# A four-layer network on one Trainium2 core: the first three steps of layer two's attention ahead of its experts

## The chip, the cores and the metric

The kernel runs on one core of a Trainium2 chip. The time is device microseconds, from one launch to its end, the median of several runs. TensorE, VectorE, ScalarE and GpSimd each work through an instruction list of their own; SyncE only issues DMAs. Semaphores tie the lists together: an instruction waits until a counter has reached a constant.

## The reference

Four layers work on x of 4 x 512 tokens and 128 channels. Layer L computes `xn = layernorm(x)`, `s = attention_L(xn)`, `g = silu(experts_L(xn))`, and `x = x + s * g`. The two halves of a layer both start from the same xn and meet in the product. The first layer's attention is a retention, the third's a gated recurrence. What matters here is the second layer (index 1):

```python
q, k, v = split(xn @ in_proj.T)                     # 16 heads of 8 channels
p = softmax(q @ k.T / sqrt(8) + causal_mask)        # 512 x 512 for each head
s = (p @ v) @ out_proj.T
top_g, top_i = top_k(softmax(xn @ gate_w + gate_b), 2)   # 8 experts, 2 for each token
out = sum_e comb[e] * (relu(xn @ W1[e] + b1[e]) @ W2[e] + b2[e])
```

The fourth layer (index 3) has a causal attention of the same shapes, and experts without a nonlinearity.

## The kernel before

The program is written by hand, engine by engine: each engine's list is a sequence of calls, and their order in the body of that engine is the order of its work. The functions exist once for each engine (`attend_tensor`, `attend_vector`, and so on). SyncE's list is a queue in which a waiting DMA holds all that stand behind it.

Layer two (run 0 of the attention) goes as follows. Norm and routing give, for each of 2048 tokens, two slots in a table in device memory that is sorted by expert and padded to 40 tiles of 128 rows. GpSimd's `send_rows` (L792, issue at L803) writes the tokens there by 2 x 16 indirect DMAs, 128 tokens each. Meanwhile `project_tensor` (L1249) makes q, k and v of the four sequences; VectorE splits q and k into three bf16 parts (L1448 to L1461), and `project_sync` (L1143) stores them in device memory as q_rows and k_rows, six DMAs for a sequence. After that come the experts (`experts1_*`, L1641 to L1775): SyncE loads the rows of ten groups of four tiles (L1651) in two passes of five. TensorE transposes a group (L1675), loads the expert numbers of the pass's 20 tiles into registers, once in a pass (`experts_of`, L1656), and multiplies with W1 and W2 (L1684, L1691). ScalarE copies the transposed rows and the weights of the tile's expert (L1743, L1748) and applies relu (L1761); VectorE adds the two biases (L1725, L1719). GpSimd stores each group (L1770), and ten stores count `rows_stored[1]` up to 160. ScalarE ends its part by waiting for these 160, because the attention's buffer `prob` lies on the experts' buffers in SBUF (L1620, L1763).

Then comes the attention (`attend_*`), as a pipeline of steps over 16 groups; a group is four heads of one sequence, and slot = group mod 4 of the buffers `stack_q` and `stack_k`. `first_stacks_sync` (L1176) loads the four slots of sequence 0, two DMAs each (L1171). Step t does

- A, for group t: masked scores into banks 0 to 2 (eleven fills, L1283 to L1291), and VectorE's maxima (L1475, eleven);
- M, for group t - 1: GpSimd splits the maxima in three parts (L1234 to L1242), TensorE turns them (L1353), ScalarE copies them (L1551), and SyncE moves them into `stack_q` (L1201);
- B, for group t - 2: scores again, less the maximum, in banks 4 to 6 (ten units, L1311 to L1333), ScalarE's exponentials (L1564), and the products with the values (L1360) in bank 7;
- O, for group t - 3: the rest of those products, transposed back (L1390) and divided (L1487, L1490).

So step 0 has only A, step 1 A and M, step 2 A, M and B, and step 3 all four. From step 3 on the list is a loop of three turns of four steps, then the rest. In steps 1 to 11 GpSimd also fetches the experts' results back, three indirect DMAs a step (`fetch_rows`, L807, issue at L813). Layer four (run 1) uses the same functions with no experts between.

The weights for the experts of layer three are loaded by five lines of SyncE's body (L2212 to L2217) between the loads of the slots and the attention; a line ahead of them waits for `rows_stored[1]` at 160:

```python
            project_sync(sp, 0)
            experts1_sync(sp)
            first_stacks_sync(sp, 0)
...
            sp.wait_ge(rows_stored[1], 160)
            sp.dma_start(gru_all, a["gru"]).then_inc(f2_weights, 16)
...
            attend_sync(sp, 0, all_steps(sp, 0))
```

They are used first by the shared expert of layer three (L1970), which waits for all of them.

## Time and profile before

| | |
|---|---|
| median of 3 runs | 1054.42 us (1050.68 to 1055.22) |
| the profiled execution's own time | 1054.25 us |
| its span | 1052.6 us |
| TensorE busy | 782.4 us, 74% of the span |
| VectorE, ScalarE, GpSimd busy | 62%, 42%, 29% |
| mean granted clock of TensorE | 0.837 of full speed |
| DMA | 82.42 MB, 78 GB/s over the span |

The span runs from the first to the last instruction. The profile shows one execution; a share of busy time is a mean over stages with different limits, so the chain of waits, which is followed back from the last instruction, and the timelines of single engines tell more of one stage. Waits are inferred from semaphores.

### The profile page before, as it was taken

Reading aid. Unit: us, or ns where it says so; the run is one execution under the profiler, and the core shown is the slowest. Engines: PE = TensorE matmul, PEld = TensorE weight load, DVE = VectorE, ACT = ScalarE, POOL = GpSimd, SP = SyncE. Lnnn points to the kernel's source line nnn. Section 1 sums busy time; section 2 is a strip of 40 time slices with the busy share of each in tenths; the row PEclk is TensorE's granted clock in tenths of the full one; section 3 lists DMA queues with packets and bytes.
Section 4 is the critical chain, followed back from the end, with each engine's and each line's share of the span. In section 5 each row is a group of like instructions: output and inputs, shape, how many; then the busy total and the mean of one; then the engine's idle time right before and its main releaser. Section 6 shows DMA issues by size and latency. Waiting matters only on the chain.

```text
span 1052.6 us, 19028 instructions
## 1 busy us (share of the span) xinstructions
PE 782.4 (74%) x6304; PEld 521.6 (50%) x6305; DVE 653.0 (62%) x1135; ACT 446.7 (42%) x954; POOL 310.3 (29%) x450
## 2 busy tenths in 40 slices
PE   3868877245078997999976556879744799999985
PEld 3446544242078974555545336756433565555442
DVE  3612566857324356888854642455796978888678
ACT  3212222240044634777765103342244127777753
POOL 2511544327601013543101471176511111111001
PEclk9889999658579896999985777985675959999998
DMA  9943000003613325332100014221420552222001
GB/s 335 320 134 121 18 15 11 9 16 135 204 41 98 72 80 108 81 79 67 37 1 1 28 50 140 69 61 27 123 61 15 179 133 57 54 56 52 2 1 40
DMA packets 72305, 82.42 MB, mean 78 GB/s; under 512 B 9664, under 2 KB 55872, under 8 KB 72000
## 3 DMA queue, kind: packets, MB, share of 16 engines
q1 hardware_dynamic: 64736, 64.22, 21.3%
q0 software_dynamic: 7520, 17.58, 5.7%
q8 instruction: 27, 0.44, 0.2%
q14 instruction: 22, 0.18, 0.1%
HBM read 47.30 MB, written 34.08 MB: 77 GB/s over the span
## 4 chain that ended last, share of the span: by engine, by line
PE 50%; DVE 18%; issue 10%; POOL 8%; ACT 7%; DMA 4%; SPq 2%; ACTq 1%; DVEq 0%; POOLq 0%
POOL rows_in L803 7%; PE banks L1360 7%; PE banks L1311 5%; PE banks L1684 4%; PE banks L1283 3%; PE banks L1691 3%; PE banks L628 2%; PE banks L889 2%; PE banks L2126 2%; PE banks L1390 2%; ACT arena L1564 2%; PE banks L373 2%; PE banks L1827 2%; PE banks L1820 2%; PE banks L1288 2%
## 5 line engine op out<-in xcount | busy, mean ns | idle before, releaser
L1475 DVE TENSOR_REDUCE arena<-banks 128x1 f32<-128x384 f32 (+3 forms) x352 | 207.5, 636 | 48.9 <-PE banks L1291 45.8
L1564 ACT ACTIVATE arena<-banks 128x512 f32<-128x512 f32 x320 | 178.1, 596 | 77.3 <-PE banks L1333 76.7
L1283 PE MATMUL banks<-arena 56*128 56x384 bf16 (+3 forms) x512 | 131.0, 321 | 2.9 <-DVE arena L1475 1.2
L1311 PE MATMUL banks<-arena 56*128 56x384 bf16 (+3 forms) x512 | 118.9, 304 | 13.1 <-DMA arena<-arena 6.8
L803 POOL DMA_INDIRECT rows_in<-xn,slots x80 | 83.0, 1038 | 79.1 <-DVE slots L756 39.6
L1288 PE MATMUL banks<-masks 64*128 64x128 bf16 (+2 forms) x352 | 90.4, 257 | 0.0
L813 POOL DMA_INDIRECT arena<-rows_out,slots x80 | 81.8, 1023 | 22.3 <-issue 22.0
L1360 PE MATMUL banks<-arena 128*9 128x512 f32 (+3 forms) x1024 | 86.8, 434 | 0.0
L1333 PE MATMUL banks<-masks 64*128 64x256 bf16 (+1 forms) x320 | 79.6, 249 | 0.0
L1311 PEld LDWEIGHTS banks<-arena 56*128 56x128 bf16 x512 | 38.8, 94 | 77.5 <-ACT arena L1564 54.1
L1291 PE MATMUL banks<-masks 64*128 64x64 bf16 (+2 forms) x352 | 73.9, 210 | 0.0
L1725 DVE TENSOR_TENSOR arena<-banks,arena 128x512 f32<-128x512 f32 x40 | 27.7, 693 | 73.0 <-PE banks L1684 73.0
L1330 PE MATMUL banks<-masks 64*128 64x128 bf16 (+1 forms) x320 | 67.0, 209 | 0.0
L1234 POOL CAST arena<-arena 128x16 bf16<-128x16 f32 x32 | 6.3, 198 | 189.6 <-DVE arena L1475 189.6
L1684 PE MATMUL banks<-arena 128*128 128x128 f32 x320 | 46.7, 295 | 13.3 <-ACT arena L1748 6.8
L1684 PEld LDWEIGHTS banks<-arena 128*128 128x128 f32 x320 | 43.3, 211 | 14.0 <-ACT arena L1748 7.0
L1283 PEld LDWEIGHTS banks<-arena 56*128 56x128 bf16 x512 | 41.7, 99 | 14.2 <-DVE arena L1475 8.1
L245 POOL TENSOR_TENSOR rstd<-var,minus_half 128x4 f32<-128x4 f32 x16 | 18.0, 1127 | 102.0 <-DVE var L180 102.0
L253 PE MATMUL banks<-const,xn 128*128 128x128 f32 x64 | 17.6, 433 | 39.2 <-ACT xn L218 24.9
L1691 PE MATMUL banks<-arena 128*128 x320 | 41.9, 276 | 0.0
L1291 PEld LDWEIGHTS banks<-masks 64*128 64x128 bf16 x352 | 35.9, 102 | 11.3 <-issue 6.1
L1748 ACT ACTIVATE arena<-arena 128x512 f32 x40 | 24.3, 618 | 39.4 <-issue 39.4
(291 smaller groups left out, 1757.3 us busy)
## 6 DMA issues: line engine op xcount, KB each, us to landing
arena<-q_rows SPq DMA_DIRECT2D x32, 224.0 KB
arena<-k_rows SPq DMA_DIRECT2D x32, 224.0 KB
rows_out<-arena POOLq DMA_DIRECT2D x22, 256.0 KB, 3.1
arena<-in_L_ffn_W SPq DMA_DIRECT2D x16, 256.0 KB, 3.3
rows_in<-zeros SPq DMA_DIRECT2D x1, 3072.0 KB, 18.3
q_rows<-arena SPq DMA_DIRECT2D x8, 384.0 KB, 2.4
k_rows<-arena SPq DMA_DIRECT2D x8, 384.0 KB, 3.6
arena<-rows_in SPq DMA_DIRECT2D x12, 256.0 KB, 3.1
```

Source lines behind the costliest of these rows:

```text
L803: pool.indirect_dma_start(out=rows_in[layer], out_offset=bass.IndirectOffsetOnAxis(ap=slots[:, k, t:t + 1].bitcast(U32), axis=0), in_=xn[: ...
L813: pool.indirect_dma_start(out=fetched[layer][:, k, t, :], out_offset=None, in_=rows_out[layer], in_offset=bass.IndirectOffsetOnAxis(ap=slo ...
L1283: pe.matmul(banks[:, bank, g * length:(g + 1) * length], stack_q[rows_at, h, qt * P:(qt + 1) * P], stack_k[rows_at, h, 0:length], start=(g ...
L1288: pe.matmul(blocks[:, :, length - P:length], ident_half[half, 0, :], later_half[half, 0, 0:heads, :], start=False, stop=False)
L1291: pe.matmul(blocks[:, :, length - P // 2:length], ident_half[half, 1, :], later_half[half, 1, 0:heads, P // 2:P], start=False, stop=True). ...
L1311: pe.matmul(banks[:, bank, col:col + SEQ - kt * P], stack_k[rows_at, h, kt * P:(kt + 1) * P], stack_q[rows_at, h, kt * P:SEQ], start=start ...
L1333: pe.matmul(blocks, ident_half[half, 1, :], earlier_half[half, 1, 0:count, :], start=False, stop=True)\
L1360: ins = pe.matmul(banks[32 * e:32 * e + D1 + 1, 7, kt * P:SEQ], v_now[:, slot, kt, e, :], prob[:, e, col:col + SEQ - kt * P], start=(kt == ...
L1475: dve.tensor_reduce(neg_max[:, st.t % 2, qt, first:first + heads], banks[:, bank, 0:heads * length].rearrange("p (g l) -> p g l", g=heads) ...
L1564: act.activation(to, scores, ACT.Exp).then_inc(at_exp, 1)
L1684: ins = pe.matmul(banks[:, 1 + k % 4, c * P:(c + 1) * P], w1_now[:, k % 4, c * P:(c + 1) * P], rowsT[:, k // 4 % 2, k % 4, :], start=True, ...
L1691: ins = pe.matmul(banks[:, 5 + k // 4 % 2, (k % 4) * D:(k % 4 + 1) * D], hidT[:, k % 4, c * P:(c + 1) * P], w2_all[:, bass.ds(experts[k], ...
```

## The change

Layer two's steps 0, 1 and 2 of the attention move ahead of its experts on every engine; the rest of the steps stays behind them. SyncE loads the four slots straight behind the stores of q and k, moves step 1's maxima, and only then goes into the loop that loads the experts' rows. The buffers follow: step 2's exponentials in `prob` must live through the experts, so the experts' buffers lie behind `prob`; bank 7 holds a sum over the experts, so every transpose goes to bank 0; the loaded rows lie in `xn`, not in `squares`. The five weight loads for layer three move into SyncE's step 16, behind the move of that step's maxima. TensorE enters the experts after all of step 2's maxima, exponentials and copied maxima. ScalarE's wait for 160 at the end of its experts stays.

```diff
-        def all_steps(eng, run):
...
-            for t in range(3):
+        FIRST_STEPS = 3
...
+        def first_steps(run, first=0, end=FIRST_STEPS):
+            for t in range(first, end):
                 yield Step(t, None, run)
...
+        def later_steps(eng, run):
             with eng.Fori(0, 3) as i:
...
                 yield Step(t, None, run)
...
+        def all_steps(eng, run):
+            yield from first_steps(run)
+            yield from later_steps(eng, run)
...
                         .then_inc(at_max_moved, 16)
+                if run == 0 and t == GROUPS:
+                    layer2_weights_sync(sp)
...
+        def layer2_weights_sync(sp):
...
+            sp.wait_ge(rows_stored[1], 160)
+            sp.dma_start(gru_all, a["gru"]).then_inc(f2_weights, 16)
+            sp.dma_start(wgu_all, a["L2_gu"]).then_inc(f2_weights, 16)
+            for n in range(2):
+                sp.dma_start(wd_all[n * 64:(n + 1) * 64], a["L2_ffn_Wd"].rearrange("e f d -> f e d")).then_inc(f2_weights, 16)
+            sp.dma_start(shared_w, a["L2_shared"]).then_inc(f2_weights, 16)
+            sp.dma_start(shared_d, a["L2_ffn_Sd"].rearrange("(c p) d -> p c d", p=P)).then_inc(f2_weights, 16)
...
-        def attend_gpsimd(pool, run, fetches):
+        def attend_gpsimd(pool, run, steps, fetches):
             OWN = 4
...
-            for t in range(GROUPS + 3):
+            for t in steps:
                 st = Step(t, None, run)
...
-            dve.memset(banks[:, 7, :], 0.0).then_inc(at_sums_zero, 1)
...
             for st in steps:
+                if st.t == 0:
+                    dve.memset(banks[:, 7, :], 0.0).then_inc(at_sums_zero, 1)
                 if st.has["A"]:
...
-        f1 = Region(prob_at, LATE)
-        rows4 = squares.rearrange("p (n j) d -> p n j d", n=4)
+        f1 = Region(prob_at + 4 * 1280, LATE)
+        rows4 = xn.rearrange("p (n j) d -> p n j d", n=4)
         rowsT = f1("rowsT", [P, 2, 4, P])
...
-            pe.wait_ge(at_biased, BATCH + 2)
...
-            pe.sem_inc(f1_turned, 4)
+            pe.wait_ge(at_max, NF * FIRST_STEPS)
+            pe.wait_ge(at_exp, NU * (FIRST_STEPS - 2))
+            pe.wait_ge(at_max_rows, FIRST_STEPS - 1)
             pe.wait_ge(f1_weights, 16 * 5)
...
                     for j in range(4):
-                        ins = pe.transpose(banks[:, (0, 7)[n % 2], j * P:(j + 1) * P], rows4[:, n % 4, j, :], C["ident"])
+                        ins = pe.transpose(banks[:, 0, j * P:(j + 1) * P], rows4[:, n % 4, j, :], C["ident"])
                     ins.then_inc(f1_turned, 1)
...
                     act.wait_ge(f1_turned, GROUPS1 * i + n + 5)
-                    act.activation(rowsT[:, n % 2, :, :].rearrange("p j s -> p (j s)"), banks[:, (0, 7)[n % 2], :], ACT.Copy)\
+                    act.activation(rowsT[:, n % 2, :, :].rearrange("p j s -> p (j s)"), banks[:, 0, :], ACT.Copy)\
                         .then_inc(f1_rowsT, 1)
...
             project_sync(sp, 0)
+            first_stacks_sync(sp, 0)
+            attend_sync(sp, 0, first_steps(0, 0, 2))
             experts1_sync(sp)
-            first_stacks_sync(sp, 0)
...
-            sp.wait_ge(rows_stored[1], 160)
-            sp.dma_start(gru_all, a["gru"]).then_inc(f2_weights, 16)
-            sp.dma_start(wgu_all, a["L2_gu"]).then_inc(f2_weights, 16)
-            for n in range(2):
-                sp.dma_start(wd_all[n * 64:(n + 1) * 64], a["L2_ffn_Wd"].rearrange("e f d -> f e d")).then_inc(f2_weights, 16)
-            sp.dma_start(shared_w, a["L2_shared"]).then_inc(f2_weights, 16)
-            sp.dma_start(shared_d, a["L2_ffn_Sd"].rearrange("(c p) d -> p c d", p=P)).then_inc(f2_weights, 16)
-            attend_sync(sp, 0, all_steps(sp, 0))
+            attend_sync(sp, 0, first_steps(0, 2, 3))
+            attend_sync(sp, 0, later_steps(sp, 0))
             experts2_sync(sp)
...
             project_gpsimd(pool, 0)
+            attend_gpsimd(pool, 0, range(FIRST_STEPS), iter(()))
             experts1_gpsimd(pool)
-            attend_gpsimd(pool, 0, fetch_rows(pool, 1, 10))
+            attend_gpsimd(pool, 0, range(FIRST_STEPS, GROUPS + 3), fetch_rows(pool, 1, 10))
             norm_gpsimd(pool, 2)
...
             project_gpsimd(pool, 1)
-            attend_gpsimd(pool, 1, iter(()))
+            attend_gpsimd(pool, 1, range(GROUPS + 3), iter(()))
             experts3_gate_gpsimd(pool)
...
             project_scalar(act, 0)
+            attend_scalar(act, 0, first_steps(0))
             experts1_scalar(act)
-            attend_scalar(act, 0, all_steps(act, 0))
+            attend_scalar(act, 0, later_steps(act, 0))
             project_out_scalar(act, 0)
...
             project_vector(dve, step, 0)
+            attend_vector(dve, step, 0, first_steps(0))
             experts1_vector(dve)
-            attend_vector(dve, step, 0, all_steps(dve, 0))
+            attend_vector(dve, step, 0, later_steps(dve, 0))
             mix_vector(dve, step, 1, lambda b: attention_s(dve, 0, b))
...
             project_tensor(pe, 0)
+            pe.sem_inc(f1_turned, 4)
+            attend_tensor(pe, 0, first_steps(0))
             experts1_tensor(pe)
-            attend_tensor(pe, 0, all_steps(pe, 0))
+            attend_tensor(pe, 0, later_steps(pe, 0))
             project_out_tensor(pe, 0)
```

The places at which instructions move, first on TensorE, between the projection's loop and the experts (L1251 is the loop, L1675 the transposes of loaded rows, L1656 the register loads). Before:

```order
L1251 REGISTER_ALU
L1251 COMPARE_AND_BRANCH
L1667 UNCONDITIONAL_BRANCH
L1667 ISA
L1675 MATMUL banks<-const,squares 128x128 x4
L1656 ISA
L1656 TENSOR_LOAD tile_expert
L1656 ISA x40
```

The experts follow the projection at once. With the change (L1302 to L1310 are fills, L1379 the products of exponentials and values, L1694 the transposes):

```order
L1270 COMPARE_AND_BRANCH
L1302 MATMUL banks<-arena 128x128 x4
L1307 MATMUL banks<-masks 128x512
L1310 MATMUL banks<-masks 128x4x64
...
L1379 MATMUL banks<-arena 9x384 x4
L1379 MATMUL banks<-arena 9x128 x4
L1686 UNCONDITIONAL_BRANCH
L1686 ISA
L1694 MATMUL banks<-const,xn 128x128 x4
L1675 ISA
L1675 TENSOR_LOAD tile_expert
L1675 ISA x40
```

Steps 0 to 2, from the first fill to step 2's products, now stand between the projection's loop and the transposes. On SyncE, from the last store of k to the first moves of maxima (L1162 stores, L1651 rows, L1171 slots, L1201 moves). Before:

```order
L1162 DMA k_rows<-arena 128x512
L1645 UNCONDITIONAL_BRANCH
L1645 ISA
L1651 ISA
L1651 DMA squares<-rows_in 128x4x128
...
L1171 DMA arena<-q_rows 56x4x512
L1171 DMA arena<-k_rows 56x4x512
L2212 DMA arena<-in_gru 128x780
L2213 DMA arena<-in_L_gu 128x2048
L2215 DMA arena<-in_L_ffn_Wd 64x16x128 x2
L2216 DMA arena<-in_L_shared 128x512
L2217 DMA arena<-in_L_ffn_Sd 128x2x128
L1201 DMA arena<-arena 3x4x512 x2
```

The rows come first, then the slots, the weights, and the moves of steps 1 and 2. With the change (L1169, L1670, L1178 and L1208 for the same four):

```order
L1169 DMA k_rows<-arena 128x512
L1178 DMA arena<-q_rows 56x4x512
L1178 DMA arena<-k_rows 56x4x512
...
L1208 DMA arena<-arena 3x4x512
L1664 UNCONDITIONAL_BRANCH
L1664 ISA
L1670 ISA
L1670 DMA xn<-rows_in 128x4x128
...
L1208 DMA arena<-arena 3x4x512 x2
L1216 DMA arena<-in_gru 128x780
L1217 DMA arena<-in_L_gu 128x2048
```

The slots' eight loads and one move stand ahead of the rows, and the weights behind the last two moves, those of steps 15 and 16.

## Rows read from the trace of the kernel before

**Rows 1.** Timeline of TensorE, layer two's start: start us, us, engine, line, operation, idle before.

```profile
256.28 1.05 PE L1263 MATMUL banks<-arena 128*128 128x128 f32 x8
...
289.18 1.11 PE L1675 MATMUL banks<-const,squares 128*128 128x128 f32 x4 [31.84 <-DMA squares<-rows_in]
...
296.84 3.78 PE L1684 MATMUL banks<-arena 128*128 128x128 f32 x16 [6.55 <-issue]
```

**Rows 2.** Timeline of GpSimd, the sends of layer two.

```profile
271.57 1.68 POOL L803 DMA_INDIRECT rows_in<-xn,slots  x1 [0.30 <-issue]
...
283.69 0.96 POOL L803 DMA_INDIRECT rows_in<-xn,slots  x1 [0.30 <-issue]
```

**Rows 3.** Timeline of SyncE's DMA queue, before and after the experts.

```profile
274.61 2.13 SPq L1162 DMA_DIRECT2D k_rows<-arena  x3
...
286.26 4.59 SPq L1651 DMA_DIRECT2D squares<-rows_in  x5
...
389.67 0.36 SPq L2212 DMA_DIRECT2D arena<-in_gru  x1
...
399.20 13.68 SPq L1201 DMA_DIRECT2D arena<-arena  x2
```

**Rows 4.** Busy time, clock and DMA in stretches of 2 us.

```profile
core 0: us, PE busy (x) PEld busy (x) DVE busy (x) ACT busy (x) POOL busy (x), PEclk, DMA share, GB/s
...
276.00:278.00 2.00, 0.00 (x0) 0.00 (x0) 0.00 (x0) 0.00 (x0) 1.60 (x2) 0.50 0.97 312
...
280.00:282.00 2.00, 0.00 (x0) 0.00 (x0) 0.00 (x0) 0.00 (x0) 1.70 (x2) 0.50 0.19 66
...
344.00:346.00 2.00, 1.41 (x6) 1.41 (x7) 0.00 (x0) 1.03 (x2) 0.00 (x0) 0.50 0.99 188
```

**Rows 5.** The same by stage: experts' pass one; their end to step 3; fourth layer.

```profile
296.84:337.80 40.96, 40.96 (x340) 40.66 (x340) 17.29 (x38) 22.87 (x40) 3.12 (x4) 0.93 0.18 53
...
386.23:416.26 30.03, 21.79 (x183) 12.52 (x184) 19.60 (x34) 6.80 (x12) 8.71 (x17) 0.66 0.58 120
...
846.41:870.51 24.10, 23.49 (x182) 13.98 (x183) 19.84 (x34) 7.93 (x13) 2.06 (x10) 0.60 0.45 108
```

**Rows 6.** Timelines of SyncE, TensorE and VectorE, fourth layer's attention, steps 0 to 2.

```profile
840.50 0.64 SPq L1171 DMA_DIRECT2D arena<-q_rows  x1
...
858.69 8.59 SPq L1201 DMA_DIRECT2D arena<-arena  x2
...
846.41 0.60 PE L1283 MATMUL banks<-arena 56*128 56x128 bf16 x4 [0.39 <-DVE logits L675]
...
870.51 0.39 PE L1283 MATMUL banks<-arena 56*128 56x128 bf16 x4
...
868.08 2.53 DVE L1475 TENSOR_REDUCE arena<-banks 128x1 f32<-128x512 f32 x4 [0.85 <-PE banks L1291]
```

**Rows 7.** Timelines of VectorE, TensorE and ScalarE, experts' end to step 3.

```profile
385.29 0.88 DVE L1719 TENSOR_TENSOR arena<-banks,arena 128x128 f32<-128x128 f32 x4 [2.13 <-PE banks L1691]
...
386.23 0.39 PE L1283 MATMUL banks<-arena 56*128 56x128 bf16 x4 [1.10 <-DVE arena L1719]
...
407.12 0.61 PE L1311 MATMUL banks<-arena 56*128 56x512 bf16 x1 [6.84 <-DMA arena<-arena]
...
416.26 0.39 PE L1311 MATMUL banks<-arena 56*128 56x512 bf16 x1
...
418.47 0.32 PE L1311 MATMUL banks<-arena 56*128 56x384 bf16 x1
...
416.86 1.09 ACT L1564 ACTIVATE arena<-banks 128x512 f32<-128x512 f32 x2 [1.10 <-PE banks L1333]
```

**Rows 8.** Timeline of ScalarE, start of the experts' pass two.

```profile
342.36 0.63 ACT L1748 ACTIVATE arena<-arena 128x512 f32 x1 [6.30 <-issue]
```

**Rows 9.** Timelines of SyncE and TensorE: last moves, and the shared expert.

```profile
521.32 8.64 SPq L1201 DMA_DIRECT2D arena<-arena  x2
...
582.96 4.96 PE L1970 MATMUL banks<-xnT,arena 128*128 x8
```

## The prediction

> **What bounds the kernel now.** I read the page first: of all lines, its chain of waits names a GpSimd one first, the sends of the rows to the experts' buffer (L803). So I went to TensorE in order of time around layer two. There is one hole of 31.84 us: the projection ends at 257.33 (256.28 + 1.05), and the next matmul, the experts' first transpose, starts at 289.18, released by the load of the rows [rows 1]. GpSimd fills that hole: 32 sends, the last from 283.69 to 284.65 [rows 2]. After that, SyncE's queue loads the rows, from 286.26 [rows 3]. Once the stores of q and k are through, the sends leave most of the DMA engines unused: 0.19 of them are busy from 280 to 282 [rows 4].
>
> Then I read the other end of the experts. TensorE begins attention's step 0 at 386.23, straight after the last bias addition [rows 7]. It does steps 0, 1 and 2, with a hole of 6.84 us ahead of step 2 that the moving of the row maxima ends (the releaser is a DMA). Step 3 begins at 416.26 [rows 7]. SyncE shows why the move was late: the five weight loads for layer three wait for the last store of the experts and go out at 389.67, and the move of step 1, which stands behind them, leaves only at 399.20 [rows 3]. So from the experts' end to step 3 it is 416.26 - 386.23 = **30.03 us**, on the path, and TensorE has 21.79 us of work in it [rows 5].
>
> **The change, part by part.** The time of step 3's start decides; behind it the order of work is the same but for the weight loads. I work out when step 3 starts, as S + a sum, where S is the start of step 0.
>
> *Start of step 0.* SyncE issues its last store of q and k within 274.61 + 2.13 = 276.74 [rows 3]. Now the eight stack loads (224 KB each) come next there, not the ten loads of rows. Step 0 needs only slot 0's pair, 448 KB. The stores keep DMA at 0.97 until about 280 [rows 4]. Stack loads alone saturate the engines at 188 GB/s, from 344 to 346 [rows 4], so slot 0 takes 459/188 = 2.4 us, and 2.9 us if the sends keep their 0.19. That gives S = 280 + 2.9 = 283. The fourth layer's attention has the same order of stores and loads: first stack load at 840.50, step 0 running at 846.41 [rows 6], thus 5.9 us or less, and 276.8 + 5.9 = 282.7. Bounds: 280.5 (nothing queues ahead) and 286 (sends and loads take the engines half and half). I take **S = 283**, the value nearest to the fourth layer's rows.
>
> *Steps 0 to 2 in the hole.* The fourth layer runs them without a stall: 846.41 to 870.51, 24.1 us, at a mean granted clock of 0.60 [rows 5, 6]; here it will be low at first too, as it is at the experts' start behind the hole. The experts wait for VectorE's last maximum of step 2: 868.08 + 2.53 = 870.61 [rows 6], so **24.2**. Before, with the hole taken out, the same three steps took 30.03 - 6.84 = 23.2; that is the lower end.
>
> *From there to the experts' first matrix products.* Transposing the first rows and loading the experts' numbers into registers took 296.84 - 289.18 = **7.7** on TensorE [rows 1]. It is not hidden now either. ScalarE and VectorE load theirs too. In the hole they did so ahead of time, now they start after step 2. ScalarE took 6.30 before its first weight copy in pass two [rows 8] and starts 0.6 us before TensorE does; so it stays just under TensorE's. Upper end: +1.
>
> *The rows' loads.* SyncE issues them behind the move of step 1. In the fourth layer that goes out at 858.69, which is 12.3 us after S [rows 6], so at 295 here. Five issues and a landing take 5 us, so the rows are there by 300 and are wanted at 283 + 24.2 = 307. Hidden, with 7 us to spare. For the same reason the sends may slip by 14 us without harm: the slow ones take 1.68 us where the others take 0.96 [rows 2], and if the last seven were all slow that would be 5 us.
>
> *The experts.* Unchanged: 386.23 - 296.84 = **89.4** [rows 1, 7]. Using bank 0 for every transpose costs nothing, since TensorE already waits for the copy of one before it issues the next but one. The buffer of the rows moves from one tile to another of the same size.
>
> *Step 3 behind the experts.* Here is a new wait. ScalarE must still see all ten stores done before it goes on; SyncE waited for the same count until 389.67 [rows 3], 3.4 us after TensorE's 386.23. Steps 0 and 1 need no exponential, so it cost nothing; step 3 needs ScalarE 0.6 us after its start (416.86 against 416.26) and TensorE needs the first result 2.2 us in, at 418.47 [rows 7]. Now it comes at 3.4 + 0.6 = 4.0. GpSimd's split of the maxima is held by the same stores. TensorE loses 1.8 to 2.2; bounds 0 (caught up within the step) and 3.5. I take **2.0**.
>
> *The weights of layer three.* Moved behind the last move, at about 529.96 [rows 9] less the gain. Before, they went out from 389.67, and the move that stood behind them had landed by 407.12 [rows 3, 7]: 17.5 us at most. The first user is the shared expert at 582.96 [rows 9], which leaves 35 us to spare. I cost it at nothing; the 53 us of layer norm and routing in between hide it, and without them it would be up to 17.5.
>
> *Sum.* Step 3's effective start was 416.26 and becomes 283 + 24.2 + 7.7 + 89.4 + 2.0 = 406.3. The gain is **10.0 us**. The profiled execution took 1054.25 us, so 1044.2; the median of the runs, 1054.42, is 0.17 above it, which I leave out.
>
> A rule to weigh. Stack loads and sends stand in different queues; alone, the sends use 0.19 of the engines [rows 4]. The Trainium skill, "DMA: Bandwidth & Descriptors", section "Queues, rings and completion order", says that each DMA engine takes turns between the queues that have work, packet by packet. By that rule, with equal packets, slot 0 takes twice its 2.4 us, S becomes 285 and the sum 1046.
>
> **The rivals.**
> 1. *The gap is too full.* The four slots' loads do not land one after the other but together: 1.8 MB at 188 GB/s is 9.8 us, S = 290, or 292 with the sends beside them. Then the gain is 1 to 3: 1051 to 1053, no change. From S = 288 on the gain is under 5.3. Against it: in the fourth layer step 0 ran at 846.41 while the later loads were still moving. Chance 0.10. The milder form, sends and loads sharing half and half, gives 1046; chance 0.08, still faster.
> 2. *Step 3 pays more.* TensorE waits at its start, loses the full clock and does steps 3 and 4 at the lower level. By the two kinds of steps 0 to 2 (24.1 against 23.2) this is under 1 us for a step, with the 3.5 above 1047. Chance 0.07.
> 3. *Slower.* The experts' pass one begins from the lower clock, after three steps that ran mostly at 1.2 GHz, and stays there. At full clock the pass is 40.96 us with TensorE busy throughout, mean clock 0.93 [rows 5]; wholly at the half clock it is about 35 us longer (40.96 x 0.93 / 0.5 = 76), so 1079. It decides from 15 us on: from there the run is over 1059. For it: the clock does fall while attention's first steps keep TensorE busy. Against it: both passes began at the half clock after a hole before, and the mean of 0.93 shows that it rose within 6 us. Chance 0.05.
> 4. *The change doesn't do what it says.* If SyncE were held ahead of the rows' loads until step 2 ends (its wait for the copied maxima), load and landing come after it: 3.3 us, 1047.5. Chance 0.02.
>
> **How the numbers follow.** My forecast has 0.68: **1044.2**, its own range 1038.5 to 1050 (below: S 2.5 sooner, no wait in step 3, 1.0 less for the steps; above: S 3 later, 1.5 more for step 3, 1 more for the registers). About 0.5%, 5.3 us, is what a measurement of this kernel can tell from no change. Faster by more: forecast, the milder form of rival 1 and rivals 2 and 4, 0.85, less 0.03 for their tails: 0.82. Within it: rival 1 and tails, 0.12. Slower: rival 3 and 0.01 for what I do not see, 0.06. The range reaches one us into rival 1: 1038.5 to 1051.
>
> **What would show it.** Right: TensorE's fills start at 282 to 286 and step 2 ends 24 us later; the first expert product at about 314.9, 18 us later than before; the last bias addition ends at about 404; step 3 starts straight behind it, and ScalarE's first exponential there some 3.4 us later; no hole ahead of step 2; the weights issued near 520, and the shared expert not waiting for them. Wrong: a start of the fills at 288 or later (rival 1); the span from first expert product to the last bias addition over 92 us, with the granted clock near 0.5 well past the pass's start (rival 3); a hole of more than 5 us in step 3 (rival 2); TensorE waiting for the rows' load after step 2 (rival 4).

## The result, and the profile after

The changed kernel takes **1048.22 us** in the median of 8 runs (1046.72 to 1050.45), the kernel before 1054.24 us in the runs beside it (8 runs, 1050.68 to 1056.35). The ratio is 0.9946, 95% interval 0.9928 to 0.9964. The gain is 6.0 us; the forecast was 10.0 (1044.2 us) with a range of 1038.5 to 1051. The profiled execution took 1050.45 us, its span is 1048.8 us.

First TensorE, in order of time, the timeline of the changed kernel (columns as in [rows 1]). L637 is the routing of a layer, L1302 and L1330 are the fills of A and B, L1372 the transposes of a step's maxima, L1694 the transposes of the experts' rows, L1703 the experts' first product, L1989 the shared expert.

```profile
233.39 0.80 PE L637 MATMUL banks<-picks,const 128*128 128x128 f32 x2 [4.27 <-DVE picks L693]
...
285.52 0.60 PE L1302 MATMUL banks<-arena 56*128 56x128 bf16 x4 [26.14 <-DMA arena<-k_rows]
...
310.27 0.66 PE L1694 MATMUL banks<-const,xn 128*128 128x128 f32 x4 [0.27 <-DVE arena L1494]
318.20 2.07 PE L1703 MATMUL banks<-arena 128*128 128x128 f32 x8 [7.28 <-ACT arena L1767]
...
407.14 0.38 PE L1330 MATMUL banks<-arena 56*128 56x512 bf16 x1 [1.38 <-DVE arena L1738]
...
411.19 0.60 PE L1330 MATMUL banks<-arena 56*128 56x512 bf16 x1 [1.69 <-ACT arena L1583]
...
412.62 0.59 PE L1372 MATMUL banks<-masks,arena 128*12 128x128 bf16 x4
...
421.57 0.39 PE L1372 MATMUL banks<-masks,arena 128*12 128x128 bf16 x4
...
575.79 1.22 PE L637 MATMUL banks<-picks,const 128*128 128x256 f32 x2 [6.21 <-DVE picks L693]
...
577.66 2.77 PE L1989 MATMUL banks<-xnT,arena 128*128 x3
```

The hole of 31.84 us of [rows 1] has become one of 26.14 us, ended by the load of slot 0, and then one of 7.28 us between the transposes and the first product, ended by ScalarE's last copy of weights. The hole of 6.84 us of [rows 7] is gone; the step that now comes first behind the experts, step 3, has a new one of 1.69 us. The shared expert does not wait for its weights.

The other engines' timelines at the same places, SyncE's queue first (L1169 stores, L1178 slots, L1670 rows, L1216 the first of the weights; L1780 is relu, L1583 the exponentials, L1253 GpSimd's split of the maxima):

```profile
276.63 2.21 SPq L1169 DMA_DIRECT2D k_rows<-arena  x3
278.94 1.23 SPq L1178 DMA_DIRECT2D arena<-q_rows  x1
...
299.14 1.10 SPq L1670 DMA_DIRECT2D xn<-rows_in  x2
...
524.26 0.42 SPq L1216 DMA_DIRECT2D arena<-in_gru  x1
...
410.62 0.20 POOL L1253 CAST arena<-arena 128x16 bf16<-128x16 f32 x1 [2.35 <-DMA rows_out<-arena]
...
307.50 2.53 DVE L1494 TENSOR_REDUCE arena<-banks 128x1 f32<-128x512 f32 x4 [0.85 <-PE banks L1310]
...
405.92 0.88 DVE L1738 TENSOR_TENSOR arena<-banks,arena 128x128 f32<-128x128 f32 x4 [2.13 <-PE banks L1710]
...
315.54 0.63 ACT L1767 ACTIVATE arena<-arena 128x512 f32 x1 [6.11 <-issue]
...
410.54 1.58 ACT L1583 ACTIVATE arena<-banks 128x512 f32<-128x512 f32 x3 [6.08 <-DMA rows_out<-arena]
```

Two rows answer to [rows 8] and to the forecast's new wait. ScalarE's 6.11 us "issue" ahead of the first weight copy are its register loads, which now stand behind step 2. Its first exponential of step 3 comes at 410.54, released by the experts' last store, 3.40 us after TensorE's 407.14. The forecast had 3.4. TensorE goes on at 411.19, 4.05 us after its start, where the forecast had the first result at 4.0. The rows' loads went out at 299.14, 11 us before the transposes that need them. ScalarE's copies ended TensorE's wait in the kernel before too, in pass two, 2.2 us behind the row of [rows 8]:

```profile
344.60 3.78 PE L1684 MATMUL banks<-arena 128*128 128x128 f32 x16 [6.79 <-ACT arena L1748]
```

Busy time by stage, of the changed kernel (columns as in [rows 4]): attention's steps 0 to 2, the experts' pass one up to the first product of pass two, step 3.

```profile
285.52:310.03 24.51, 23.86 (x182) 14.09 (x182) 19.46 (x33) 6.85 (x12) 3.98 (x15) 0.59 0.41 100
318.20:365.71 47.51, 40.45 (x340) 40.14 (x341) 17.88 (x40) 25.36 (x46) 3.87 (x5) 0.93 0.24 66
407.14:418.79 11.65, 9.96 (x115) 5.31 (x115) 6.58 (x13) 6.33 (x12) 4.97 (x10) 0.85 0.14 41
```

**One stretch for all comparisons.** From layer two's routing to layer three's (the first matmul of L637 in each) the profile of before takes 349.08 us (232.01 to 581.09) and that of the changed kernel 342.40 (233.39 to 575.79): 6.7 us less. The kernel before ends the stretch with this row:

```profile
581.09 1.22 PE L637 MATMUL banks<-picks,const 128*128 128x256 f32 x2 [6.21 <-DVE picks L693]
```

All that the change touches lies in it. Outside of it the changed kernel's profile is 1.4 us later ahead of the routing and loses another 1.1 in layer three's experts; the last experiment shows that these come and go.

A second profile of the kernel before, in the last experiment, has only 341.98 us in the stretch, 7.1 less than the first. So one profile of each kernel does not show a gain; that rests on the medians. The table below compares with the first profile, from which the forecast was made. That profile's execution (1054.25 us) lies at the median of its kernel; the changed kernel's (1050.45) is the slowest of its eight.

Four terms were forecast for the path up to step 3's start, and one behind it:

| term | forecast | measured | how measured |
|---|---|---|---|
| start of step 0, on the clock of before | 283 | 284.1 | 285.52 less 233.39 - 232.01 |
| steps 0 to 2, to VectorE's last maximum | 24.2 | 24.5 | 307.50 + 2.53 - 285.52 |
| from there to the first expert product | 7.7 | 8.2 | 318.20 - 310.03 |
| experts | 89.4 | 88.9 | 407.14 - 318.20 |
| what step 3 pays for its wait | 2.0 | 3.4 | below |

For the last: with a steady step of 8.37 us, step 3's transposes came 2.69 us after the step's start before (418.95 - 416.26) and the next step's 8.37 later. Now these are 412.62 - 407.14 = 5.48 and 421.57 - 412.62 = 8.95, together 3.4 more.

The misses add up to 2.8 us. Another 0.45 is lost between step 16's transposes and the output projection: 18.68 us against 18.23, where four transposes ran at 1.09 us against 0.64. 10.0 - 2.8 - 0.45 is 6.7, the gain of the stretch against the first profile of before.

### The profile page after: what moved, and what is told of

Same layout as the page of the kernel before. It is cut to its first block, busy times and chain, and to the rows that moved or that the text cites. A ratio compares the mean times of both kernels' runs of the same rounds, so it can differ in the third digit from the quotient of the medians.

```text
span 1048.8 us, 19029 instructions
## 1 busy us (share of the span) xinstructions
PE 789.9 (75%) x6304; PEld 525.6 (50%) x6305; DVE 653.3 (62%) x1135; ACT 446.2 (43%) x954; POOL 310.5 (30%) x450
## 4 chain that ended last, share of the span: by engine, by line
PE 52%; DVE 21%; issue 9%; ACT 7%; POOL 5%; DMA 3%; ACTq 1%; SPq 1%; DVEq 0%; POOLq 0%
PE banks L1379 7%; PE banks L1330 5%; POOL rows_in L803 4%; PE banks L1302 4%; PE banks L1703 4%; PE banks L1710 3%; PE banks L628 2%; PE banks L1409 2%; PE banks L889 2%; PE banks L2145 2%; ACT arena L1583 2%; PE banks L373 2%; PE banks L1307 2%; PE banks L1846 2%; PE banks L1839 2%
## 5 line engine op out<-in xcount | busy, mean ns | idle before, releaser
L1583 ACT ACTIVATE arena<-banks 128x512 f32<-128x512 f32 x320 | 178.0, 596 | 76.5 <-PE banks L1352 69.5
L1302 PE MATMUL banks<-arena 56*128 56x384 bf16 (+3 forms) x512 | 133.8, 327 | 27.2 <-DMA arena<-k_rows 26.1
L1330 PE MATMUL banks<-arena 56*128 56x384 bf16 (+3 forms) x512 | 120.1, 307 | 9.2 <-ACT arena L1583 7.1
L1379 PE MATMUL banks<-arena 128*9 128x512 f32 (+3 forms) x1024 | 86.8, 434 | 0.0
L1330 PEld LDWEIGHTS banks<-arena 56*128 56x128 bf16 x512 | 39.0, 94 | 73.5 <-ACT arena L1583 55.4
L1310 PE MATMUL banks<-masks 64*128 64x64 bf16 (+2 forms) x352 | 75.1, 213 | 0.0
L1302 PEld LDWEIGHTS banks<-arena 56*128 56x128 bf16 x512 | 42.5, 100 | 38.1 <-DMA arena<-k_rows 26.3
L1253 POOL CAST arena<-arena 128x16 bf16<-128x16 f32 x32 | 6.3, 196 | 178.9 <-DVE arena L1494 176.5
L1703 PE MATMUL banks<-arena 128*128 128x128 f32 x320 | 45.7, 291 | 14.3 <-ACT arena L1767 14.3
L1703 PEld LDWEIGHTS banks<-arena 128*128 128x128 f32 x320 | 42.2, 207 | 14.8 <-ACT arena L1767 14.8
L253 PE MATMUL banks<-const,xn 128*128 128x128 f32 x64 | 17.7, 432 | 39.1 <-ACT xn L218 24.9
L1570 ACT ACTIVATE arena<-banks 12x512 bf16<-12x512 f32 x32 | 18.3, 571 | 63.1 <-PE banks L1372 63.1
L1310 PEld LDWEIGHTS banks<-masks 64*128 64x128 bf16 x352 | 36.7, 104 | 12.6 <-issue 7.9
```

The source lines that it names most:

```text
L1302: pe.matmul(banks[:, bank, g * length:(g + 1) * length], stack_q[rows_at, h, qt * P:(qt + 1) * P], stack_k[rows_at, h, 0:length], start=(g ...
L1310: pe.matmul(blocks[:, :, length - P // 2:length], ident_half[half, 1, :], later_half[half, 1, 0:heads, P // 2:P], start=False, stop=True). ...
L1330: pe.matmul(banks[:, bank, col:col + SEQ - kt * P], stack_k[rows_at, h, kt * P:(kt + 1) * P], stack_q[rows_at, h, kt * P:SEQ], start=start ...
L1379: ins = pe.matmul(banks[32 * e:32 * e + D1 + 1, 7, kt * P:SEQ], v_now[:, slot, kt, e, :], prob[:, e, col:col + SEQ - kt * P], start=(kt == ...
L1583: act.activation(to, scores, ACT.Exp).then_inc(at_exp, 1)
L1703: ins = pe.matmul(banks[:, 1 + k % 4, c * P:(c + 1) * P], w1_now[:, k % 4, c * P:(c + 1) * P], rowsT[:, k // 4 % 2, k % 4, :], start=True, ...
```

## The experiments

My theory after the result was that the two halves of the change do different things. The weights' move removes the hole of 6.84 us. The steps' move takes three steps off the path behind the experts, and puts nearly as much on it ahead of them: the late slots, the register loads and step 3's wait. Each of these should come off by itself. The rivals: the steps' move is the gain and the weights are hidden either way; or the costs hide behind one another.

All times are medians, each beside runs of the kernel before on the same chip; "stretch" is the one defined above, from one profile of each kernel; by the first two rows it can differ by 7 us for the same kernel.

| kernel | us (runs) | before beside it | ratio, 95% | stretch |
|---|---|---|---|---|
| before | 1054.24 (8) | | | 349.08 |
| before, once more | 1050.5 (1) | 1053.88 | | 341.98 |
| the change | 1048.22 (8) | 1054.24 | 0.9946 (0.9928 to 0.9964) | 342.40 |
| weights only | 1049.4 (8) | 1055.83 | 0.9938 (0.9914 to 0.9962) | 342.63 |
| steps only | 1058.89 (12) | 1055.83 | 1.0033 (1.0014 to 1.0052) | 352.34 |
| no store waits | 1045.76 (6) | 1055.83 | 0.9904 (0.9875 to 0.9933) | 339.40 |
| no wait of ScalarE | 1047.09 (1) | 1053.88 | | 340.26 |
| slots early | 1042.49 (6) | 1055.83 | 0.9874 (0.9845 to 0.9902) | 335.55 |
| registers ahead | 1037.82 (5) | 1053.88 | 0.9844 (0.9829 to 0.9859) | 330.03 |
| all three | 1035.48 (5) | 1053.88 | 0.9825 (0.9806 to 0.9845) | 327.06 |
| all three, one line moved | 1030.53 (6) | 1055.51 | 0.9764 (0.9737 to 0.9792) | 323.31 |

### Weights only

The kernel before, with nothing changed but the place of the five weight loads:

```diff
                         .then_inc(at_max_moved, 16)
+                if run == 0 and t == GROUPS:
+                    layer2_weights_sync(sp)
...
             first_stacks_sync(sp, 0)
-            sp.wait_ge(rows_stored[1], 160)
-            sp.dma_start(gru_all, a["gru"]).then_inc(f2_weights, 16)
...
             attend_sync(sp, 0, all_steps(sp, 0))
```

> The kernel before, with only the five weight loads of layer three moved into step 16. Theory A (the gain is made of two parts, and the hole of 6.84 us ahead of step 2 is the larger one): the move of step 1 goes out as soon as the maxima are copied, the hole shrinks to under 1 us, and the time is 1047 to 1048.5, as good as the whole change. Rival (filling the hole ahead of the experts is what pays, and the late move only filled time that was lost anyway): the hole stays above 4 us, and the time is 1052 or more.

Measured: 1049.4 us, 0.9 above the range expected, ratio 0.9938. Timelines of TensorE and SyncE, the start of step 0, that of step 2, and the moves of steps 1 and 2:

```profile
387.71 0.39 PE L1295 MATMUL banks<-arena 56*128 56x128 bf16 x4 [1.10 <-DVE arena L1731]
...
401.63 0.61 PE L1323 MATMUL banks<-arena 56*128 56x512 bf16 x1
...
399.17 8.61 SPq L1201 DMA_DIRECT2D arena<-arena  x2
```

Step 2's row has no idle time before it: steps 0 and 1 take 13.92 us, against 20.89 in [rows 7]. That the move waited in SyncE's queue behind the weights is shown. This half alone gains as much as the whole change, as far as can be told: the two intervals overlap almost wholly.

### Steps only

The changed kernel with the five loads put back between the experts and the attention:

```diff
-                if run == 0 and t == GROUPS:
-                    layer2_weights_sync(sp)
...
             attend_sync(sp, 0, first_steps(0, 2, 3))
+            layer2_weights_sync(sp)
             attend_sync(sp, 0, later_steps(sp, 0))
```

> The changed kernel with the weight loads back ahead of step 3 on SyncE. Theory A: the load of the next slot and the move of step 3 stand behind the weights and the wait for the stores; step 4 then waits for them 7 to 10 us, and the time is 1055 to 1058: moving the steps alone gives nothing. Rival (the weights' place is worth little once the steps are ahead, since step 3 waits for the same stores anyway): 1048 to 1050.

Measured: 1058.89 us, slower than before and 0.9 above the range expected. Timelines of TensorE and SyncE, then two stretches of 10 us:

```profile
411.46 0.59 PE L1370 MATMUL banks<-masks,arena 128*12 128x128 bf16 x4
...
426.34 0.60 PE L1328 MATMUL banks<-arena 56*128 56x512 bf16 x1 [7.17 <-DMA arena<-arena]
...
431.95 0.59 PE L1370 MATMUL banks<-masks,arena 128*12 128x128 bf16 x4
...
417.13 0.84 SPq L1208 DMA_DIRECT2D arena<-arena  x1
```

```profile
410.00:420.00 10.00, 9.15 (x83) 4.37 (x83) 5.22 (x10) 5.69 (x11) 4.01 (x8) 0.66 1.10 258
420.00:430.00 10.00, 3.57 (x26) 1.60 (x28) 1.35 (x2) 1.20 (x2) 0.82 (x4) 0.68 0.73 146
```

The hole is back, 7.17 us, now ahead of step 4: the next move behind the weights is step 3's. It costs more there. From step 3's transposes to step 4's it is 20.49 us where a steady step takes 8.37; beyond the hole that is 5 us, at a granted clock of 0.66 to 0.68. So moving the steps alone buys a worse place for the same hole.

### No store waits, and no wait of ScalarE

The changed kernel without ScalarE's wait for the ten stores; in the first of the two GpSimd doesn't wait for the tenth store either before it splits the maxima, and its loop over the stores is written out for that.

```diff
-            act.wait_ge(rows_stored[1], 160)
...
+                if group < GROUPS1 * PASSES[1] - 1:
                     pool.wait_ge(rows_stored[1], 16 * group + 16)
```

> The changed kernel without ScalarE's wait for the ten stores at the end of the experts, and with GpSimd going on to step 3 without waiting for the tenth store. Theory A (step 3 lost 3.3 us to this wait, 11.65 us against 8.37 of step 4): step 3 takes 8.4 to 9.2 us, the time is 1045 to 1046. Rival (step 3 is long because TensorE falls to the lower clock and the loop starts empty, whoever is waited for): step 3 stays above 10.5 us, and the time is within 1 us of the changed kernel.

> The changed kernel without ScalarE's wait for the ten stores; GpSimd still waits for the last one before it splits step 2's maxima. The run without either wait had step 3's transposes of the maxima 2.9 us after the step's start, the changed kernel 5.5. Theory A (ScalarE's wait was the one TensorE saw first, GpSimd's comes behind it): the hole of 1.7 us in step 3 goes, yet the transposes come late, at 4 to 5.5, so 0.5 to 2.5 us of the 3.2 come back, 1046 to 1048. Rival B (GpSimd's wait is hidden): all 3.2 come back, transposes at 2.9.

Measured: 1045.76 us without both, 1047.09 in the one run without ScalarE's. TensorE's timeline of the first, step 3's start and the transposes of steps 3 and 4:

```profile
408.10 0.38 PE L1330 MATMUL banks<-arena 56*128 56x512 bf16 x1 [1.38 <-DVE arena L1738]
...
411.00 0.39 PE L1372 MATMUL banks<-masks,arena 128*12 128x128 bf16 x4
...
419.38 0.39 PE L1372 MATMUL banks<-masks,arena 128*12 128x128 bf16 x4
```

and of the second:

```profile
407.06 0.38 PE L1330 MATMUL banks<-arena 56*128 56x512 bf16 x1 [1.37 <-DVE arena L1738]
...
411.91 0.39 PE L1372 MATMUL banks<-masks,arena 128*12 128x128 bf16 x4 [1.89 <-POOL arena L1261]
...
419.95 0.39 PE L1372 MATMUL banks<-masks,arena 128*12 128x128 bf16 x4
```

From the step's start to step 4's transposes: 14.43 us in the changed kernel, 12.89 without ScalarE's wait, 11.28 without both, and 11.06 before. So all of the 3.4 us but 0.2 goes with the two waits, about half at each removal. What goes with ScalarE's wait is not the wait alone: in both runs the fills and transposes of step 3 stay at 0.39 us and less, where the changed kernel has 0.60. The run with the registers ahead, below, tells the two apart. When ScalarE's wait is gone, TensorE stops a little further on at GpSimd's, which the releaser names (L1261 is the last of the five instructions that split the maxima).

### Slots early

The slots' eight loads put behind the stores of the third sequence instead of the fourth, as in layer four:

```diff
-                if run == 1 and b == 2:
+                if b == 2:
                     first_stacks_sync(sp, run)
...
             project_sync(sp, 0)
-            first_stacks_sync(sp, 0)
```

> The changed kernel with the loads of the four slots behind the third sequence's stores of q and k instead of the fourth's, as the fourth layer has it. Theory A (step 0's start is set by slot 0's load, which queues behind the fourth sequence's stores): TensorE's first fill starts 6 to 8 us sooner, at about 21 us after the projection's last matmul instead of 26.1, and with it the rows' turn; time 1041 to 1043. Rival (GpSimd, busy with the sends until 286.65 of the changed kernel's trace, then holds the split of step 1's maxima): the start moves, but step 1's turn of the maxima waits, and the gain is under 3 us: 1045 to 1048.

Measured: 1042.49 us. Timelines of SyncE and TensorE:

```profile
273.05 1.11 SPq L1178 DMA_DIRECT2D arena<-q_rows  x1
...
279.55 0.60 PE L1302 MATMUL banks<-arena 56*128 56x128 bf16 x4 [19.31 <-DMA arena<-k_rows]
```

The loads go out 5.9 us sooner than in the changed kernel and the fills begin 6.0 us sooner (6.8 counted from the routing). The stretch is 6.85 us shorter. From the first issue to the first fill it takes 6.5 us here and 6.6 there. The start of step 0 is on the path with its whole length.

### Registers ahead

The changed kernel, with pass one's expert numbers loaded into registers while TensorE, ScalarE and VectorE wait for the slots:

```diff
             pe.sem_inc(f1_turned, 4)
+            pe.wait_ge(route_slots, 2)
+            ahead = experts_of(pe, 1, 0, 4 * GROUPS1)
             attend_tensor(pe, 0, first_steps(0))
-            experts1_tensor(pe)
+            experts1_tensor(pe, ahead)
...
-                experts = experts_of(pe, 1, 4 * GROUPS1 * i, 4 * GROUPS1)
+                experts = ahead if i == 0 else experts_of(pe, 1, 4 * GROUPS1 * i, 4 * GROUPS1)
```

and the same for the two other engines (VectorE without the wait). The loop over the two passes is written out on all three for this.

> The changed kernel, but TensorE, ScalarE and VectorE load the twenty expert numbers of pass one before attention's step 0, in the gap in which they wait for the slots, and no longer behind step 2. Theory A (the forecast's term of 7.7 us is the register loads, on the path, and the gap would hide them): after step 2's last maximum only the four transposes, ScalarE's copy of them and four weight copies stand before the first expert product, 3 to 3.5 us where the changed kernel's profile has 8.2; so 4.5 to 5 us sooner, 1043 to 1044.5 on a chip where the changed kernel takes 1048 to 1049. Rival B (what follows step 2 is not the register loads but the wait for the rows or the weights of the experts): the first product still comes 8 us after the last maximum, no change against the changed kernel. Rival C (the loads ahead delay step 0 as much as they save): the first fill or the first maximum comes 4 us or more later.

Measured: 1037.82 us, about 10 below the changed kernel, twice what I expected. Timelines of TensorE, VectorE and ScalarE, and pass one as a stage:

```profile
308.16 0.66 PE L1693 MATMUL banks<-const,xn 128*128 128x128 f32 x4
309.50 0.71 PE L1702 MATMUL banks<-arena 128*128 128x128 f32 x4 [0.69 <-ACT arena L1760]
...
395.13 0.38 PE L1330 MATMUL banks<-arena 56*128 56x512 bf16 x1 [1.45 <-DVE arena L1737]
...
399.13 0.39 PE L1330 MATMUL banks<-arena 56*128 56x512 bf16 x1 [1.64 <-ACT arena L1583]
...
400.10 0.39 PE L1372 MATMUL banks<-masks,arena 128*12 128x128 bf16 x4
...
408.41 0.39 PE L1372 MATMUL banks<-masks,arena 128*12 128x128 bf16 x4
...
305.57 2.54 DVE L1494 TENSOR_REDUCE arena<-banks 128x1 f32<-128x512 f32 x4 [0.85 <-PE banks L1310]
...
307.39 0.62 ACT L1765 ACTIVATE arena<-arena 128x512 f32 x1
```

```profile
309.50:354.25 44.75, 38.32 (x340) 38.05 (x341) 17.88 (x40) 26.82 (x48) 3.87 (x5) 0.96 0.28 77
```

Three things came together. From the last maximum (305.57 + 2.54 = 308.11) to the first product it is 1.4 us, not 8.2: ScalarE has its numbers and copies the first weights at 307.39, before step 2 ends, which I had put behind it. Pass one is 2.8 us shorter, of which 2.1 are TensorE's same 340 matmuls taking 38.32 us instead of 40.45; most of the rest is a shorter wait ahead of pass two, 6.43 us against 7.06. From 310 to 315 the granted clock is 1.00 here; in the changed kernel it is 0.57 from 315 to 320 and 0.75 from 320 to 325. So the wait of 7.28 us cost a second time, through the clock. And step 3 with its wait of 1.64 us stays at the full clock here (0.39 us for the fill that took 0.60). From its start to step 4's transposes it takes 408.41 - 395.13 = 13.28 us with both store waits still there: 2.2 more than before, where the changed kernel takes 3.4 more. The 1.15 between them goes with the lower clock.

Not all of this repairs something that the change broke. In the kernel before TensorE also needed 7.66 us from the first transposes to the first product, most of it its own register loads [rows 1], and its pass one also began at the lower clock (granted 0.50 from 296.84 to 301.84; 40.97 us of matmuls up to pass two). The same loads could be put into its hole of 31.84 us; no run tried that.

### All three, and one line moved

The three repairs in one kernel; VectorE's register loads first stood ahead of its part of the projection, then two lines lower, behind the counts that TensorE's projection waits for:

```diff
-            dve.wait_ge(route_slots, 2)
-            ahead = experts_of(dve, 1, 0, 4 * GROUPS1)
-            project_vector(dve, step, 0)
+            ahead = project_vector(dve, step, 0)
...
                     dve.sem_inc(at_rows_stored[n], STORES)
+                dve.wait_ge(route_slots, 2)
+                ahead = experts_of(dve, 1, 0, 4 * GROUPS1)
```

> The changed kernel with all three repairs: the slots loaded behind the third sequence's stores, no wait of ScalarE or GpSimd for the last store of the experts, and pass one's expert numbers in registers ahead of the first steps (VectorE's ahead of its part of the projection, which it delays by about 1 us, since the gap it now has there is 5.4 us and the loads take 6.5). If the three terms are on one path they add up: 1042.5 of the run with early slots, less 3.2 (the wait in step 3), less 4.5 to 5 (the registers), plus 0 to 1.1 = 1034.5 to 1036. If two of them hide behind the same thing, 1038 to 1041.

> The run with all three repairs, with one line moved: VectorE's loads of the expert numbers stand behind the two counts that let TensorE begin the projection, no longer ahead of them. In that run the projection began 16.0 us after the routing's last matmuls, 7.4 us later than in the changed kernel, and the first fill came 51.3 us after them, no sooner than with the slots loaded late. Theory A (the three terms do add up, and the miss of the combined run was that its register loads held the projection): the projection begins 8.6 us after the routing again, the first fill 45.3 to 46.5 us after it, and the time is 5 to 6 us below the combined run's 1035.5: 1029.5 to 1030.5. Rival B (the slots' early loads and the rest hide behind the same thing, the sends of the rows or GpSimd): the first fill comes sooner, but the first expert product does not, and the time stays within 1.5 us of 1035.5.

Measured: 1035.48 us, then 1030.53. TensorE's timeline of the first, the start of the projection and of the fills:

```profile
248.22 2.05 PE L1280 MATMUL banks<-arena 128*128 128x512 f32 x2 [14.74 <-DVEq L1459]
...
283.54 0.60 PE L1302 MATMUL banks<-arena 56*128 56x128 bf16 x4 [18.91 <-DMA arena<-k_rows]
```

and of the second:

```profile
241.50 3.75 PE L1280 MATMUL banks<-arena 128*128 128x512 f32 x4 [7.34 <-DVEq L1459]
...
280.04 0.61 PE L1302 MATMUL banks<-arena 56*128 56x128 bf16 x4 [17.26 <-DMA arena<-k_rows]
...
306.00 2.05 PE L1705 MATMUL banks<-arena 128*128 128x128 f32 x16 [0.69 <-ACT arena L1763]
```

The releaser "DVEq L1459" in the first is VectorE's queue at the first of these counts: I had counted 1 us for the loads and overlooked that TensorE's projection waits behind them, 7.4 us. That the first of the two came out within its range of 1034.5 to 1036 is luck: this miss was made up for by the registers, which alone gain twice the 4.5 to 5 that I had put into the sum. With the line moved the terms do add up, at 1030.53 us for an expected 1029.5 to 1030.5: alone they gain 5.7, 2.5 and 10.4 on the changed kernel's median, 18.6 in sum; together it is 17.7. The first fill comes 47.1 us after the routing, 0.6 later than expected. Against the runs of before beside it this kernel gains 25.0 us.

### The kernel before once more

> The kernel before once more, to see how far a second profile of it moves by itself. Theory A (the 1.4 us by which layer two's routing started later in the changed kernel's profile, and the 1.1 us more in the third layer's experts, vary from run to run): routing starts between 232 and 234.3, and that stretch of layer three takes 48.5 to 50.4. Rival B (they belong to the change): 232.0 and 49.0 as in the first profile, within 0.2.

Measured: 1050.5 us in one run. Timelines of TensorE and SyncE, and two stretches: the first 10 us of layer three's experts, and what lies between layer two's attention and the next routing (output projection and norm).

```profile
233.62 0.80 PE L637 MATMUL banks<-picks,const 128*128 128x128 f32 x2 [4.27 <-DVE picks L693]
...
404.20 0.61 PE L1311 MATMUL banks<-arena 56*128 56x512 bf16 x1 [3.35 <-DMA arena<-arena]
...
393.00 3.69 SPq L2216 DMA_DIRECT2D arena<-in_L_shared  x1
```

```profile
629.91:639.91 10.00, 9.77 (x57) 8.95 (x58) 2.87 (x7) 4.23 (x9) 0.00 (x0) 0.66 0.58 168
542.76:575.60 32.84, 18.48 (x97) 16.57 (x97) 19.79 (x40) 15.39 (x57) 4.07 (x4) 0.66 0.00 0
```

The routing starts at 233.62, and layer three's experts take 50.52 us, just over the 50.4 expected: both of the differences that the changed kernel showed outside the stretch are there without the change as well. The granted clock of those experts' first 10 us is 0.66 here and 0.68 in the changed kernel, 0.76 in the first profile of before. The second stretch is 32.84 us long at a clock of 0.66; in the first profile of before and in that of the changed kernel it is 35.5 at 0.50. Most of all, the hole ahead of step 2 is 3.35 us here, with the issue of one weight load at 3.69 us instead of the 5.82 that it took in the first profile, between the last two rows of [rows 3]. From routing to routing it is 575.60 - 233.62 = 341.98 us here, as short as in the changed kernel's profile; the hole (3.5 us) and the output projection with the norm (2.7) make most of the 7.1 us. This execution is among the fastest of its kernel. The hole that the weights made differs from run to run. That goes with the spread of the times: 1050.32 to 1059.59 in 19 runs of before, 1047.81 to 1050.88 in the 8 of the weights' move alone.

## Why the prediction was right in sign and too large

- **Step 0's start.** Forecast 283, measured 284.1 on the clock of before. 0.7 of the 1.1 is the last store, which ended 2.1 us later than before while the routing was 1.4 later; the rest is the loads, 6.6 us from the first issue to the first fill for 5.9 in the fourth layer's rows. The milder form of rival 1 had 285, so the measured value lies between the two. The Trainium skill, "DMA: Bandwidth & Descriptors", section "Queues, rings and completion order", says that each DMA engine takes turns between the queues that have work, packet by packet; by that rule the prediction came to 285 as well, and no run here shows how the DMA engines were shared. In the early slots' run the loads took the same 6.5 us at a moment when the stores stood on both sides of them, so these runs don't tell what the sends took from them.
- **Steps 0 to 2 and the experts.** 24.5 and 88.9 for 24.2 and 89.4: right.
- **The transposes and register loads: right in size, wrong in the engine.** 8.2 for 7.7. The forecast had TensorE's own loads end last ("it stays just under TensorE's"). The wait of 7.28 us was ended by ScalarE: behind its loads stand four copies of weights and one of rows, from 315.54 to 318.20, and the forecast counted none of them. The kernel before shows the same in its pass two, at 344.60. That the two engines need about the same time kept the number close, which was luck. Of the 8.2 us 7.7 were on the path before as well.
- **The rows' loads.** Hidden, as forecast: issued from 299.14 on, wanted at 310.27, and TensorE did not wait for them.
- **Step 3's wait: the step that failed most.** It was put at 2.0 and measured 3.4, near the end of its bounds (3.5). The delay itself was right, 3.4 us, and so was its price at the full clock: with both waits and no fall of the clock, step 3 lost 2.2 us in the run with the registers ahead. What the term left out is that TensorE dropped to its lower level there: by the same comparison another 1.15. Rival 2 had this fall, for under 1 us a step, but not its sign: the hole was 1.69 us and not over 5. GpSimd's split of the maxima, which the forecast named without a price of its own, costs 1.6 us when it is the only wait left (12.89 against 11.28).
- **The weights.** Costed at nothing where they went, and that is right: the shared expert doesn't wait. The hole that they left went as forecast; but its 6.84 us are those of one profile, and another has 3.35. The sum ran over the hole and the steps together. Taken apart, its 10.0 us were 6.8 for the weights and 3.2 for the steps; the weights alone gave 6.4, and what the steps added is nothing measurable in the time. Here is why: step 0 started at 284.1, only 5.0 us before the rows had come in the kernel before (289.18). So of 24.5 us of steps 5.0 lay in the old hole, and 19.5 went onto the path to take 23.2 off it, and step 3's 3.4 us took most of what was left. The term for the steps was small against the bounds on it, and all three misses fell on it.
- **The tail.** 0.45 us of slower transposes ahead of the output projection were not in the forecast; they are there in some profiles and not in others (1.09 us in the changed kernel, 0.63 with ScalarE's wait gone, 0.99 in the second profile of before).
- **Rivals 1, 3 and 4** did not come: the start is below 288, the clock is back at 1.00 from 325 on, 7 us into pass one, and no load of rows was waited for. The numbers nearest to the measured 1048.22 are the 1047.5 of rival 4 and the 1047 of rival 2, so nearness in time says nothing here of the mechanism.

What stays open is why the clock falls in step 3 in one run and not in another with the same wait, how much of the weights' hole in a run is the issue of the loads and how much their transfer, and what the registers ahead would gain in the kernel before.

## What to carry to other kernels

Before work is moved into a gap, ask when it can start there: here only 5 us of a hole of 31.84 us were left once the slots had landed. And list what else could go into the gap, or was done in it for nothing: ScalarE's register loads and first weight copy had been, and TensorE's own loads could have been. Measure the halves of a change that moves two things: one half, a single place in SyncE's queue, held all of the gain that could be measured. And a wait for a stage's last stores should be asked for again when the stage behind it changes: it was free while two steps without exponentials followed, and cost 3.4 us, 1.15 of it through the clock, as soon as a full step did.

## What the hardware did that I had not expected

- TensorE's granted clock differs between runs at the same work. The fill after a wait of 1.69 us took 0.60 us in the changed kernel (granted clock 0.66 from 410 to 415, so partly at the lower of its two levels, 1.2 GHz), and 0.39 after a wait of 1.64 us in the run with the registers ahead (1.00 from 395 to 405), both behind experts at the full clock. The output projection and the norm behind layer two's attention took 35.5 us at 0.50 in one profile of before, and 32.84 at 0.66 in the other.
- The same five weight loads held the next move for 6.84 us in one run and 3.35 in another, and the issue of one of them (128x512) alone took 5.82 and 3.69 us.
